# Five layer stages of one kernel put into a single block, each engine going straight on into the next

## The diff under test

The five stage functions no longer open a block. They allocate their tiles and semaphores side by side (tiles from the left and from the right end of the memory in turn, matmul banks by number) and return their steps for each engine. One function, run_layers, opens a single block, in which each engine's program calls these steps; the first steps of the next stage stand between the last turns of the stage at hand. No barrier is left between the five; one is left ahead of the experts. The set-up of the mixture (norms, transposes and splitting of its constants) stands among the last turns of the first stage. A wait guards each place where the next stage takes a tile, a bank or rows of X that the stage before still uses. In the cross stage the turns are also put in another order: the feature and value tiles are doubled, the input norms run a turn further ahead, and X of a turn is written inside the next turn.

```diff
-        chain = (lambda: stage_conv_gru(nc, X, W, landed, rest), lambda: stage_attention(nc, X, W, 0, ctx_in),
-                 lambda: stage_soft_mixture(nc, X, W), lambda: stage_attention(nc, X, W, 1, ctx_in),
-                 lambda: stage_cross(nc, X, W, ctx_in, mask), lambda: stage_experts(nc, X, W, erms, ew1, ew2, landed, sorted_rows, results, out))
-        for stage in chain:
-            with nc.cleanup_on_exit():
-                stage()
+        with nc.cleanup_on_exit():
+            run_layers(nc, X, W, ctx_in, mask, landed, rest)
+        with nc.cleanup_on_exit():
+            stage_experts(nc, X, W, erms, ew1, ew2, landed, sorted_rows, results, out)
```

The vector engine's program from the second attention into the cross stage, in run_layers (the other engines and borders are built alike):

```diff
+            at1.turn(0, 0)
+            at1.steady_turns()
+            cross.start_tail()
+            dve.wait_ge(a1.tail.done.sem, a1.tail.done.now(3, 1))
+            cross.norm_inputs(0)
+            at1.turn(a1.last - 2, 1)
+            cross.write_inputs(0)
+            cross.norm_inputs(1)
+            at1.turn(a1.last - 1, 0)
+            cross.write_inputs(1)
+            at1.divide(a1.last - 1, 1)
+            at1.take_moments(a1.last - 1)
+            cross.norm_inputs(2)
+            at1.divide(a1.last, 0)
+            cross.head_norms(0)
+            at1.divide(a1.last, 1)
+            cross.scale_heads(0)
+            cross.write_inputs(2)
+            at1.take_moments(a1.last)
+            cross.head_norms(1)
+            cross.mask_scores(0)
+            cross.scale_heads(1)
+            cross.invert(0)
+            dve.wait_ge(a1.tail.done.sem, a1.tail.done.now(a1.last, 1))
+            cross.norm_inputs(3)
+            cross.all_turns()
```

The tensor engine's, from the first stage into the first attention:

```diff
+            conv.turn(cg.last - 1, True, False, False)
+            conv.turn_ff(cg.last)
+            for c in range(4):
+                conv.ff1(cg.last, c)
+            pe.wait_ge(cg.sigmoids.sem, cg.sigmoids.now(cg.last, 2))
+            at1.project_bias()
+            mix.wait_slots()
+            at0.transposes(0)
+            conv.ff2(cg.last)
+            at0.queries_keys(0)
+            at0.values(0)
...
+            at0.turn(-1, 1)
+            pe.wait_ge(cg.tail.added.sem, cg.tail.added.now(cg.last, 1))
+            at0.turn(0, 0)
+            at0.steady_turns()
```

The vector engine's turn of the cross stage:

```diff
-            def turn(t, one, two, three):
-                copy_probs(t)
-                if three:
-                    norm_inputs(t + 3)
-                if two:
-                    head_norms(t + 2)
-                if one:
-                    mask_scores(t + 1)
-                if three:
-                    write_inputs(t + 3)
-                if two:
-                    scale_heads(t + 2)
-                if one:
-                    invert(t + 1)
-                dve.wait_ge(residual_done.sem, residual_done.now(t, 1))
-                dve.wait_ge(projected.sem, projected.now(t, 1))
-                tail.moments_vector(dve, t, p_y, residual[:, :, :])
-                tail.write_vector(dve, t, lambda j: X[:, bass.ds(t * NT + j, 1), :])
+        def turn(t, par, one, two, three, four, behind=True):
+            if two:
+                head_norms(t + 2)
+            copy_probs(t)
+            if behind:
+                tail.write_vector(dve, t - 1, lambda j: X[:, bass.ds((t - 1) * NT + j, 1), :])
+            if three:
+                write_inputs(t + 3)
+            if one:
+                mask_scores(t + 1)
+            if two:
+                scale_heads(t + 2)
+            dve.wait_ge(residual_done.sem, residual_done.now(t, 1))
+            dve.wait_ge(projected.sem, projected.now(t, 1))
+            tail.moments_vector(dve, t, p_y, residual[:, :, :])
+            if one:
+                invert(t + 1)
+            if four:
+                norm_inputs(t + 4)
+            if not one:
+                tail.write_vector(dve, t, lambda j: X[:, bass.ds(t * NT + j, 1), :])
```

More of the change, by code:

```diff
@@ L1 @@
+from collections import namedtuple
 from contextlib import ExitStack
@@ new lines, in tile_of, with source, by_seq, by_tile @@
+    def tile_of(g, j):
+        return X[:, bass.ds(g * GT + j, 1), :]
+    def source(k, g, j):
+        if k == CONV:
+            return tile_of(g, j)
+        return (x_conv if k == GRU else x_gru)[:, j, :].unsqueeze(1)
+    def by_seq(a):
+        return a.rearrange("p (b s) -> p b s", s=SEQ)
+    def by_tile(a):
+        return a.rearrange("p (j d) -> p j d", d=D)
+    def steady_turns(engine, turn):
+        engine.wait_ge(landed["x"], 16)
+        with engine.Fori(0, TURNS - 3) as g:
+            turn(g, True, True, True)
@@ L544, in stage_attention @@
+    return steps(last=TURNS - 1, sync=sync, scalar=scalar, gpsimd=gpsimd, tensor=tensor, vector=vector, tail=tail,
+                 conv_added=conv_added, gru_added=gru_added, sigmoids=sigmoids, gated=gated, gelu_done=gelu_done)
+def stage_attention(nc, X, W, layer, ctx_in, banks, earlier=None):
     NT = 2
@@ new lines, in stage_attention, with tiles, here, first @@
+    exped = sig("exped", 2)
+    probs_turned = sig("probs_turned", NB)
+    probs_copied = sig("probs_copied", NB)
+    weighted = sig("weighted", 2)
+    inverted = sig("inverted", 2)
+    normed = sig("normed", 2)
+    projected = sig("projected")
+    residual_done = sig("residual_done")
+    centred_done = sig("centred_done")
+    def tiles(t):
+        return X[:, bass.ds(t * NT, NT), :]
+    def here(t):
+        return not isinstance(t, int) or 0 <= t < TURNS
+    def first(t):
+        return isinstance(t, int) and t == 0
@@ new lines, in second, with steady_turns, sync @@
+    def second(t):
+        return not isinstance(t, int) or t >= 2
+    def steady_turns(engine, turn):
+        with engine.Fori(0, (TURNS - 4) // 2) as k:
+            turn(2 * k + 1, 1)
+            turn(2 * k + 2, 0)
+    def sync(sp):
+        with sp.Fori(0, TURNS) as t:
+            sp.wait_ge(turned.sem, turned.before(t, 1))
+            sp.dma_start(c_in[:, :, :], ctx_in[bass.ds(t * TN, TN), :].rearrange("(j p) d -> p j d", p=P))\
+                .then_inc(c_landed.sem, 16)
+        sp.wait_ge(c_landed.sem, 16 * TURNS)
@@ new lines, in weigh, with project, turn @@
+            last.then_inc(weighted.sem, 1)
+        def project(t):
+            pe.wait_ge(normed.sem, normed.now(t, 2))
+            for j in range(NT):
+                last = pe.matmul(p_y[:, j, :], mixed[:, j * P:(j + 1) * P], w_o, start=True, stop=True)
+            last.then_inc(projected.sem, 1)
+        def turn(t, par):
+            if here(t):
+                turn_probs(t, 0)
+            if here(t - 1):
+                project(t - 1)
+            if here(t + 2):
+                transposes(t + 2)
+            if here(t + 1):
+                scores(t + 1, 1 - par, 0)
+            if here(t + 2):
+                queries_keys(t + 2)
+            if here(t):
+                weigh(t, par, 0)
+                turn_probs(t, 1)
+            if here(t + 1):
+                scores(t + 1, 1 - par, 1)
+            if here(t + 2):
+                values(t + 2)
+            if here(t):
+                weigh(t, par, 1)
@@ new lines, in invert, with normalise, shift @@
+        def invert(t, p):
+            dve.wait_ge(weighted.sem, weighted.now(t, p + 1))
+            nc.vector.reciprocal(rsum[:, p, :], p_o[:, 1, :]).then_inc(inverted.sem, 1)
+        def normalise(t, p):
+            dve.wait_ge(projected.sem, projected.before(t, 1))
+            dve.wait_ge(inverted.sem, inverted.now(t, p + 1))
+            nc.vector.tensor_tensor(mixed[:, p * P:(p + 1) * P], p_o[:, 0, :], rsum[:, p, :], ALU.mult)\
+                .then_inc(normed.sem, 1)
+        def shift(t, p):
+            take_max(t, p)
+            subtract_max(t, p)
@@ new lines, in vector @@
+        return steps(set_scales=set_scales, add_bias=add_bias, start=start, divide=divide, shift=shift,
+                     take_moments=take_moments, turn=turn, steady_turns=lambda: steady_turns(dve, turn))
+    return steps(last=TURNS - 1, sync=sync, scalar=scalar, gpsimd=gpsimd, tensor=tensor, vector=vector, tail=tail,
+                 buffers=buffers, signals=signals, y_const=y_const, turned=turned, shift_done=shift_done,
+                 v_spread_done=v_spread_done, probs_copied=probs_copied)
@@ L952, in stage_soft_mixture @@
+def stage_soft_mixture(nc, X, W, cg):
     C = SLOTS // P
@@ L1066, in _, with second, steady_turns, gpsimd @@
+    def second(t):
+        return not isinstance(t, int) or t >= 2
+    def steady_turns(engine, turn):
+        with engine.Fori(0, (TURNS - 4) // 2) as k:
+            turn(2 * k + 1, 1)
+            turn(2 * k + 2, 0)
+    def gpsimd(pool):
+        def start():
             credit(pool, rooted, normed, residual_done, x_parted, x_split)
+        def start_tail():
             tail.credit_pool(pool)
+        def slot_root():
             pool.wait_ge(prep_v, 1)
             nc.gpsimd.tensor_tensor(slot_rn[:, :], slot_sq[:, 1, :], W["minus_half"][:, 0:C], ALU.pow).then_inc(prep, 1)
+        def split_w1():
@@ new lines, in keep_residual, with turn @@
```

(279 more changed lines are left out.)

2807 lines of the change are left out of this document (1395 added, 1412 removed).

## The computation

```python
x = _layernorm(x + conv_mingru_ff(x))                      # causal conv, min-GRU scan, GELU feed-forward
x = _layernorm(x + attention(x, ctx_1024))                 # 16 heads of 8 features
x = _layernorm(x + soft_mixture(x))                        # 512 slots, dispatch and combine softmax
x = _layernorm(x + windowed_attention(x))                  # the same 16 heads, window of 32
x = _layernorm(x + cross_attention(ctx_1024, x, mask))     # 2 heads of 64 features, masked
x = _layernorm(x + top2_experts(x))                        # 14 routed and 2 shared experts
```

## The kernel as it stood

| what | value |
|---|---|
| time, median of 3 runs | 1484.06 us (1483.9 to 1488.53) |
| the profiled execution's own time | 1485.32 us |
| its span in the trace | 1483.5 us |
| busy: PE, DVE, ACT, POOL | 1171.4, 887.5, 858.1, 604.3 us |

### One profiled run, no edit

How to read it: one execution, slowest core, us unless ns; L and a number is a source line. 1 busy time by engine, 2 the same in 40 slices (tenths; PEclk the granted TensorE clock), 3 DMA queues, 4 the chain that set the end, 5 groups by cost and what they waited for, 6 DMA issues and landing times. The chain is left out here.

```text
span 1483.5 us, 31005 instructions
## 1 busy us (share of the span) xinstructions
PE 1171.4 (79%) x10000; PEld 824.8 (56%) x10031; DVE 887.5 (60%) x2229; ACT 858.1 (58%) x1860; POOL 604.3 (41%) x816
## 2 busy tenths in 40 slices
PE   2777779998499999999997899983776768919845
PEld 1454456766355555555554566663666665619822
DVE  3677548887366666666663577774788635117612
ACT  3667446664377777777773656642777636207513
POOL 1444324443322222222221344433565525757753
PEclk9789979999699999999998899996999958959978
DMA  9900000000000000000000000000000000123342
GB/s 298 88 0 0 1 19 11 14 11 6 0 1 0 0 0 0 0 0 0 0 0 1 2 1 0 0 1 29 11 14 13 5 1 24 53 69 101 104 157 58
DMA packets 55537, 40.56 MB, mean 27 GB/s; under 512 B 14432, under 2 KB 50016, under 8 KB 55344
## 3 DMA queue, kind: packets, MB, share of 16 engines
q1 hardware_dynamic: 50096, 27.42, 8.8%
q0 software_dynamic: 4512, 9.32, 2.0%
q10 hardware_dynamic: 864, 3.02, 0.5%
HBM read 23.21 MB, written 16.53 MB: 27 GB/s over the span
## 5 line engine op out<-in xcount | busy, mean ns | idle before, releaser
L1163 ACT ACTIVATE sm_hidden<-sm_p_h 128x1024 f32<-128x1024 f32 x128 | 124.2, 1023 | 104.2 <-PE sm_p_h L1248 102.1
L1258 PE MATMUL sm_p_g<-sm_hidden,sm_combine_t 128*64 128x512 f32 x512 | 124.1, 606 | 0.8 <-ACT sm_hidden L1163 0.8
L904 DVE TENSOR_REDUCE at_neg_max<-at_p_s 128x16 f32<-128x1024 f32 x64 | 78.3, 1224 | 54.4 <-PE at_p_s L755 54.4
L2031 POOL DMA_INDIRECT results<-ex_y_out,ex_x_in x77 | 75.8, 985 | 32.0 <-issue 18.6
L684 POOL TENSOR_TENSOR at_centred<-at_tail_total,at_tail_moments 128x256 f32<-128x256 f32 x32 | 19.6, 612 | 167.9 <-DVE at_tail_moments L97 167.9
L1081 POOL TENSOR_TENSOR sm_rnorm<-sm_floor_ssq,minus_half 128x1 f32<-128x1 f32 x32 | 17.6, 548 | 161.1 <-DVE sm_floor_ssq L1325 161.1
L910 DVE TENSOR_TENSOR at_shifted<-at_p_s,at_neg_max 128x1024 f32<-128x1024 f32 x64 | 78.4, 1225 | 6.7
L669 POOL TENSOR_TENSOR at_spread_k<-at_k_t,pack 128x1024 f32<-128x1024 f32 x32 | 60.6, 1893 | 53.3 <-ACT at_k_t L844 53.3
L869 ACT ACTIVATE at_probs_t<-at_p_pt 128x512 f32<-128x512 f32 x128 | 69.6, 594 | 19.8 <-PE at_p_pt L766 19.1
L755 PE MATMUL at_p_s<-at_spread_k,at_spread_q 64*128 64x256 f32 x512 | 74.6, 411 | 0.0
L766 PE MATMUL at_p_pt<-pack,at_probs 128*128 128x128 f32 x512 | 71.6, 284 | 2.6 <-ACT at_probs L862 2.5
(11 more groups left out here) (333 smaller groups left out, 3467.5 us busy)
## 6 DMA issues: line engine op xcount, KB each, us to landing
ex_x_in<-sorted_rows SPq DMA_DIRECT2D x77, 65.0 KB, 1.9
sorted_rows<-zeros SPq DMA_DIRECT2D x1, 4966.5 KB, 41.0
ew<-w SPq DMA_DIRECT2D x1, 2048.0 KB, 13.2
at_c_in<-ctx SPq DMA_DIRECT2D x16, 128.0 KB, 2.1
cr_c_in<-ctx SPq DMA_DIRECT2D x16, 128.0 KB, 2.1
ex_rows<-results SPq DMA_DIRECT2D x4, 512.0 KB, 8.1
ex_rows<-results ACTq DMA_DIRECT2D x4, 512.0 KB, 8.6
out<-X SPq DMA_DIRECT2D x8, 256.0 KB, 2.3
```

The costliest lines, as they stand in the source:

```text
L904: nc.vector.tensor_reduce(neg_max[:, p, :], p_s[:, p, :, :, :, :].rearrange("p h b j k -> p (h b j) k"), AX_X, ALU.max, negate=True).then_ ...
L1163: nc.scalar.activation(hidden[:, c, :, :].rearrange("p b h -> p (b h)"), p_h[:, c % 2, :, :].rearrange("p b h -> p (b h)"), ACT.Gelu).then ...
L1258: last = pe.matmul(p_g[rows(b), :], combine_t[:, par, c, rows(b)], hidden[:, c, b, :], start=(c == 0), stop=(c == C - 1))
L2031: nc.gpsimd.indirect_dma_start(out=results, out_offset=bass.IndirectOffsetOnAxis(ap=x_in[:, s, D + 1:D + 2].bitcast(I32), axis=0), in_=y_o ...
```

## Expected

At the borders drain, barrier and fill were taken as the bound, no engine; in the cross stage, the vector engine's turn with its wait. 1484 - 51 (borders) - 17 (cross stage) = 1416 us, between 1393 and 1441.

## On the chip

New time over old: 0.9593, so faster.

The changed kernel takes 1424.91 us (median of 4 runs, 1420.51 to 1428.85), against 1486.3 us for the kernel before on the same occasions: a ratio of 0.9593, with a 95% interval of 0.9569 to 0.9617. That is 4.1% or about 60 us faster. The profiled execution's span is 1420.1 us.

What follows compares the result with a forecast made beforehand.

Steps and rivals of the forecast that it cites:

- 51 us at the borders: Four borders between the five stages: 70% of the ideal 73 us gain was taken as what would come.
- 17 in the cross stage: Cross stage: writing X in the next turn saves 1.1 us a turn, 17 us, of at most 19 us.
- At the borders no engine is the limit: Four borders: the 136 us of stretches go to draining one pipeline, the barrier and filling the next.
- Two readings in this step: Border stretches: matrix engine busy 67.4 of 136 us, granted clock 0.58 to 0.70 there against 1.00 inside the stages.
- The ideal gain at the borders is 73 us: Four borders: overlapped drain and fill leave the busiest engine's work at steady-stage share, gaining 16 + 21 + 17 + 19 us.
- The share of each border: First to fourth border: ideal gains of 16, 21, 17 and 19 us, of which 70% in all was taken.
- the wait of 1.28 us a turn goes away: Cross stage, 10.0 us turns: writing X in the next turn hides the vector engine's wait for the reciprocal root.
- little other idle was left to the vector engine: Cross stage: beyond the hidden 1.28 us wait, the vector engine has little idle time in a turn.
- The rival told in the prediction: Early waiting steps block the drain: four borders lose 5 us each, cross turns 0.3 us; about 1509 us, chance slower 0.03.

## Looking back

### Why the prediction was right, and where a term was off

The kernel got 60 us faster, from 1486.3 to 1424.9 us (ratio 0.9593, 0.9569 to 0.9617). The forecast was 1416 us, between 1393 and 1441, so the direction and the range held. It added 51 us at the borders and 17 in the cross stage; by the runs it was 52 and 8. That the sum is near is in part luck: by the traces the first border and the cross stage gave about 8 us less each than was told, and the other three borders 12 us more together. The main cause is that steps of the next stage run among the last turns of the stage at hand. With the single block kept and nothing interleaved the kernel took 1464.2 us (0.9871 of the time before), so the interleaving, with the mixture's set-up moved into the first stage, is worth 41 us of the 60. The barriers, with what could start early once they were gone, were worth 11 us: with every stage in a block of its own and only the new cross stage kept, the kernel took 1477.5 us (0.9947). The new cross stage gives the last 8.

The points below measure by one landmark in the traces, the vector engine's first sum in the layer-norm tail of a turn (called the tail sum). A border is the stretch from the last tail sum of a stage to the first of the next; a leg runs from the first tail sum of a stage to the first of the next, so it holds the stage's turns and one border.

Point by point:

- At the borders no engine is the limit; the time goes to draining, barrier and filling. Right. The stretch from the last tail sum of a stage to the first of the next shrank from 166.5 us in all to 83.9 us with the same number of matmuls in the kernel, and the granted clock in them rose from between 0.68 and 0.77 to between 0.83 and 1.00. Two readings in this step were off, and neither carries the sum: the matrix engine's busy time in the four windows adds up to 68.4 us, not 67.4, and the full clock inside the stages holds for the mixture and the cross stage, while the first stage had 0.89.
- The ideal gain at the borders is 73 us, and 70% of it, 51 us, will come. The four legs gave 55.6 us, 76% of the ideal. What the borders gave beyond that is lost inside the stages: from first to last tail sum they grew by 27 us in all as their last turns took in the next stage's steps. The 70% was a guess that no row carried.
- The share of each border was less well told. With 70% of 16, 21, 17 and 19 us it should have been 11, 15, 12 and 13 us; it was 3.3, 20.0, 15.6 and 16.6. The first border got little. A likely reason stood in the diff: the mixture's set-up moved from the second border to the first stage's last turns. Ahead of the mixture it had taken 6.7 us (in the trace before, from its first instruction at 375.88 us to the first norm of a tile at 382.58), and the first stage, from first to last sum, now takes 127.4 us instead of 119.7. With nothing interleaved and the set-up back in its own stage it took 119.9 us. How much of the growth is the set-up's, and how much the attention's first steps', was not tried. The two borders together gave 23.3 us where 26 were forecast. In the timeline after the change, the first attention's second input copy also stands behind the first stage's last reciprocal root, since the GpSimd engine's program has them in that order:

```profile
186.33 0.40 POOL L673 COPY at_x_in<-X 128x256 f32<-128x256 f32 x1
...
193.31 1.89 POOL L679 TENSOR_TENSOR at_spread_k<-at_k_t,pack 128x1024 f32<-128x1024 f32 x1 [6.58 <-ACT at_k_t L858]
...
195.50 1.02 POOL L119 TENSOR_TENSOR cg_tail_rstd<-cg_tail_var_eps,minus_half 128x4 f32<-128x4 f32 x1
196.48 0.40 POOL L673 COPY at_x_in<-X 128x256 f32<-128x256 f32 x1
```

  From the first copy to the attention's first tail sum it takes 31.2 us (186.33 to 217.51), and 30.1 us before (189.26 to 219.34): this chain was not shortened, only begun 2.9 us earlier.
- In the cross stage the wait of 1.28 us a turn goes away; I take 1.1 us a turn, 17 us. This is the term that was mis-sized. The wait did go: with X written at the end of its own turn again, the vector engine waited 18.6 us in 16 turns, the stage took 149.4 us, where it took 148.75 before the change, and the kernel 1432.1 us. But the turn shrank by only 0.6 us on average, 9.0 us in all (148.75 to 139.80), and 3.8 of these came in the last three steps, where the stage drains. Turns at the full clock came to 8.65 to 9.12 us, 0.9 to 1.4 us less than the 10.01 before, as forecast. Seven of the 15 steps from one tail sum to the next had a granted clock of 0.83 and took 9.97 to 10.20 us, about as long as before. With the matrix engine's pause of 1.32 us ahead of the scores filled by useless matmuls, the clock stayed at 1.00, the longest steady turn was 9.34 us, the stage took 134.7 us, and the kernel 1415.6 us (0.954). The forecast had said that little other idle was left to the vector engine, and at the full clock that holds (busy 8.17 of 8.65 us). What failed is the 1.1 us itself: it priced every turn at the clock of before and looked at the vector engine alone. The new order of steps moves the matrix engine's pauses too: its longest in a steady turn was 0.88 us before, with the clock at 1.00 in all of them, and is 1.25 to 1.46 us now. That filling the pause kept the clock up puts the fall down to the pause. A turn as short as 8.7 us is not needed for the fall: with X written at the end of its own turn, full-clock turns of 9.6 us had the pause of 1.32 us as well, and seven of the first 12 steps had a clock of 0.75 to 0.84. The rows of the kernel before could not show this.
- The rival told in the prediction was that an early step which waits blocks the drain, so that each border loses 5 us. No leg lost. The stages did grow by the 27 us named above, and the borders shrank by three times that. How much of the 27 us is such waiting is open: work moved in as well, and the vector engine was busy 16.7 us longer between first and last tail sums.

On the clock, the lower level nearly doubled the time of a group of matmuls: the eight of the cross stage's mixing step took 1.91 us where the granted clock was 0.50, and 1.06 us where it was 1.00. The Trainium skill, page "TensorE: Matmul & The Clock Gate", section "A second HAM failure mode: psum-queue depth-cycling", tells of a kernel in which the matrix engine idles briefly and often between groups of matmuls and the clock swings between its two levels, 1.2 and 2.4 GHz. The trace agrees: the changed cross stage's pauses in its steady turns are of 0.1 to 1.5 us, and its granted clock goes from 1.00 to 0.50 and back within a turn.

### What to carry to other kernels

When stages of a pipeline meet, taking the barrier away is the small part (11 us here for four borders); the fill of the next stage has to be written in among the drain of the last (41 us), and the stages will grow by part of it (27 us here). For the gain at a border, put the work in the stretch at the share and clock of a steady stage, expect only a part of what that leaves (76% here), and look for set-up that moves from one border to another. After reordering a turn, read the matrix engine's pauses and the granted clock of each turn again: a new order can gather its idle time into one longer pause (0.88 to 1.32 us here, with less idle in all), and filling that pause was worth 5 us of the stage here.

### What the runs showed of the hardware that was not expected

- More matmuls made a stage faster: four more 128x256 matmuls a turn took the cross stage from 139.80 to 134.74 us, with the granted clock at 1.00 where seven steps had had 0.83.
- The clock fell in turns whose longest pause of the matrix engine was 1.25 to 1.36 us; the same pause was there in turns in which it did not fall. In the steady turns of the kernel before, which idled more in all (2.85 us in 10.01) but never for more than 0.88 us at once, it stayed at 1.00. What decides in which turn it falls is open.
- One vector instruction took much longer the first time it was reached. In the kernel without interleaving, the 128x4 operation on cr_var_eps took 2.79 us in the first turn of the cross stage and 0.17 us in the second (below) and in all later ones. In the kernel before it took 1.92 us the first time, and in the changed kernel, where it stands between turns of the attention, 0.17. No run here shows the cause.

```profile
998.43 2.79 DVE L1867 TENSOR_SCALAR cr_var_eps<-cr_moments 128x4 f32<-128x4 f32 x1
...
1007.35 0.17 DVE L1867 TENSOR_SCALAR cr_var_eps<-cr_moments 128x4 f32<-128x4 f32 x1
```
